# Splitting TensorE's unit in a two-pass attention kernel: the second first-score moves between the halves of the value pass

**Trace summary.** How to read it: one execution, slowest core, us unless ns; L and a number is a source line. 1 busy time by engine, 2 the same in 40 slices (tenths; PEclk the granted TensorE clock), 3 DMA queues, 4 the chain that set the end, 5 groups by cost and what they waited for, 6 DMA issues and landing times.

```text
span 583.2 us, 14658 instructions
## 1 busy us (share of the span) xinstructions
PE 494.9 (85%) x4178; PEld 349.9 (60%) x4178; DVE 388.0 (67%) x1257; ACT 321.6 (55%) x727; POOL 270.8 (46%) x526
## 2 busy tenths in 40 slices
PE   3667999999889999999899877998899999999900
PEld 2222455555555555555555444987699999999900
DVE  5558776787788778777877745457565655556346
ACT  1213777667766676767676667353345444454533
POOL 4445303445644563455435545253025666666620
PEclk9987999999999999999999999898899999999965
DMA  8272331342222212221232100002302222222157
GB/s 260 61 223 54 99 89 42 88 119 68 57 58 77 72 46 62 73 71 42 72 82 59 35 12 15 20 10 84 85 22 81 67 75 81 70 77 68 45 173 259
DMA packets 63100, 45.94 MB, mean 79 GB/s; under 512 B 8787, under 2 KB 58555, under 8 KB 63052
## 3 DMA queue, kind: packets, MB, share of 16 engines
q1 hardware_dynamic: 58508, 36.92, 22.5%
q0 software_dynamic: 4544, 8.44, 4.4%
HBM read 25.19 MB, written 20.78 MB: 79 GB/s over the span
## 4 chain that ended last, share of the span: by engine, by line
PE 41%; issue 22%; POOL 16%; DVE 9%; DMA 5%; SPq 3%; POOLq 2%; ACT 1%; DVEq 0%; ACTq 0%
PE ps L1090 15%; PE ps L1079 4%; PE ps L1080 4%; PE ps L1081 4%; PE ps L714 3%; POOL xrows L434 3%; DVE negmax L942 3%; PE ps L689 3%; PE ps L702 2%; POOL t L401 2%; POOL y L404 2%; POOL t L403 2%; POOL t L402 2%; DMA ka<-dk 1%; DMA xs<-L_attn_x 1%
## 5 line engine op out<-in xcount | busy, mean ns | idle before, releaser
L942 DVE TENSOR_REDUCE negmax<-ps 128x2 f32<-128x512 f32 x256 | 171.4, 680 | 69.8 <-PE ps L689 67.3
L499 ACT ACTIVATE probs<-ps 128x512 f32<-128x512 f32 x256 | 138.6, 595 | 46.4 <-PE ps L702 46.0
L689 PE MATMUL ps<-ka,qa 128*128 128x512 bf16 x256 | 89.0, 396 | 17.4 <-DVE negmax L942 9.9
L702 PE MATMUL ps<-qa,ka 128*128 128x256 bf16 x512 | 79.3, 274 | 6.6 <-DMA qa<-mT 6.0
L434 POOL DMA_INDIRECT xrows<-xrow,slot x64 | 63.7, 996 | 20.5 <-issue 20.5
L714 PE MATMUL ps<-probs,vx 128*32 128x256 f32 x1024 | 69.5, 385 | 0.0
L1310 POOL DMA_INDIRECT orows<-vx,probs x40 | 42.1, 1053 | 51.3 <-DVE vx L1248 41.2
L702 PEld LDWEIGHTS ps<-qa,ka 128*128 128x128 bf16 x512 | 45.2, 100 | 31.1 <-ACT probs L499 12.2
L401 POOL TENSOR_TENSOR t<-y 128x2 f32<-128x2 f32 x48 | 9.7, 202 | 111.4 <-DVE y L827 105.7
L689 PEld LDWEIGHTS ps<-ka,qa 128*128 128x128 bf16 x256 | 24.1, 98 | 55.0 <-DVE negmax L942 40.2
L1310 POOL DMA_INDIRECT orows<-vx,ka x38 | 39.8, 1046 | 21.4 <-DVE vx L1248 13.3
(11 more groups left out here) (206 smaller groups left out, 1130.7 us busy)
## 6 DMA issues: line engine op xcount, KB each, us to landing
qa<-dq SPq DMA_DIRECT2D x32, 128.0 KB, 2.1
ka<-dk SPq DMA_DIRECT2D x128, 32.0 KB, 1.9
probs<-xrows SPq DMA_DIRECT2D x20, 129.0 KB, 2.2
ka<-xrows SPq DMA_DIRECT2D x19, 129.0 KB, 2.2
dq<-qk_parts SPq DMA_DIRECT2D x16, 128.0 KB, 2.3
dk<-qk_parts SPq DMA_DIRECT2D x16, 128.0 KB, 2.4
w1f<-L_ffn_W SPq DMA_DIRECT2D x1, 2048.0 KB, 9.0
records<-L_ffn_W SPq DMA_DIRECT2D x8, 256.0 KB, 3.3
```

The lines of the kernel that those rows point to most:

```text
L499: nc.scalar.activation(probs[g % 2][:, 2 * (k % 2) + a, :, :].rearrange("p q t -> p (q t)"), ps_st[a], ACT.Exp).then_inc(s["exp_r"], 1)
L689: nc.tensor.matmul(ps_s1[q][:, :, :], qa[par][:, g, q * P:(q + 1) * P], ka[par][:, g, j:j + 2, :], start=True, stop=True).then_inc(s["s1_p ...
L702: last = nc.tensor.matmul(ps_st[a][:, q * S:(q + 1) * S], ka[bp][:, g, j, q * P:(q + 1) * P], qa[bp][:, g, :], start=True, stop=True)
L942: nc.vector.tensor_reduce(negmax[:, q, 2 * u:2 * u + 2], ps_s1[q], AX.X, ALU.max, negate=True).then_inc(s["max_r"], 1)
```

**Starting point.**

| | us |
|---|---|
| median of 3 runs | 582.91 (581.46 to 590.32) |
| the profiled execution's own time | 585.09 |
| its span | 583.2 |
| busy in the span: PE, DVE, ACT, POOL | 494.9, 388.0, 321.6, 270.8 |
| the loop with first scores | about 46 to 339 of the span |

**Computes.**

```python
q = _split_heads(x @ Wq.T, b, s)          # x is the normalised input
k = _split_heads(x @ Wk.T, b, s)
v = _split_heads(x @ Wv.T, b, s)
q_c = q - q.mean(axis=-1, keepdims=True)
k_c = k - k.mean(axis=-1, keepdims=True)
cov = jnp.einsum('bhqd,bhkd->bhqk', q_c, k_c) / d
q_var = (q_c * q_c).sum(axis=-1, keepdims=True) / (d - 1)
k_var = (k_c * k_c).sum(axis=-1, keepdims=True) / (d - 1)
var = jnp.einsum('bhqo,bhko->bhqk', q_var, k_var) / d
attn = jax.nn.softmax(cov + var, axis=-1)
out = jnp.einsum('bhqk,bhkd->bhqd', attn, v)
```

**Modification.** The work of a unit stays the same, and so do the waits with their semaphores and values and the other engines' programs. TensorE's order in a unit was: both first scores, step_a, both second scores, step_maxima, the whole value pass, step_b. It becomes: first score of half 0, step_a, second scores of head 0, first half of the value pass (in units that have one), first score of half 1, second scores of head 1, step_maxima, second half of the value pass, step_b. The wait for the group's exponentials (`exp_r`) moves up with the first half of the value pass.

```diff
--- before.py
+++ after.py
@@ -677,43 +677,60 @@
                     if not isinstance(i, int) or i == B - 2:
 
                         prev[:] = ("x2_r", i - 2), ("on_r", (i - 2) * G + 1), ("pos_r", i - 3)
-                    for u in range(UNITS):
-                        if has(i, 0):
-                            g = u // 2
-                            if u % 4 == 0:
-                                pe.wait_ge(s_ld[u // 4], LOADS * (i + 1))
-
-                            j = 2 * (u % 2)
-                            for q in range(QT):
-                                wait(pe, s["max_r"], QT * (UNITS * i + u - 1) + q + 1)
-                                nc.tensor.matmul(ps_s1[q][:, :, :], qa[par][:, g, q * P:(q + 1) * P], ka[par][:, g, j:j + 2, :],
-                                                 start=True, stop=True).then_inc(s["s1_ps"], 1)
-                        step_a(i, par, u)
+                    def first_scores(u, q):
+
+                        g, j = u // 2, 2 * (u % 2)
+                        if u % 4 == 0 and q == 0:
+                            pe.wait_ge(s_ld[u // 4], LOADS * (i + 1))
+                        wait(pe, s["max_r"], QT * (UNITS * i + u - 1) + q + 1)
+                        nc.tensor.matmul(ps_s1[q][:, :, :], qa[par][:, g, q * P:(q + 1) * P], ka[par][:, g, j:j + 2, :],
+                                         start=True, stop=True).then_inc(s["s1_ps"], 1)
+
+                    def second_scores(u, a):
+
                         b, k, lag = pass2_at(i, u)
-                        if has(i, lag):
-                            bp = (par + lag) % 2
-                            if k == 0:
-                                pe.wait_ge(s["mrow_in"], MROWS * (b + 1))
-                            for a in range(2):
-                                h = 2 * k + a
-                                g, j = h // HG, h % HG
-                                wait(pe, s["exp_r"], H * b + h - 1)
-                                for q in range(QT):
-                                    last = nc.tensor.matmul(ps_st[a][:, q * S:(q + 1) * S], ka[bp][:, g, j, q * P:(q + 1) * P], qa[bp][:, g, :], start=True, stop=True)
-                                last.then_inc(s["st_ps"], 1)
-                        step_maxima(i, par, u)
+                        bp = (par + lag) % 2
+                        if k == 0 and a == 0:
+                            pe.wait_ge(s["mrow_in"], MROWS * (b + 1))
+                        h = 2 * k + a
+                        g, j = h // HG, h % HG
+                        wait(pe, s["exp_r"], H * b + h - 1)
+                        for q in range(QT):
+                            last = nc.tensor.matmul(ps_st[a][:, q * S:(q + 1) * S], ka[bp][:, g, j, q * P:(q + 1) * P], qa[bp][:, g, :], start=True, stop=True)
+                        last.then_inc(s["st_ps"], 1)
+
+                    def heads(u, q):
+
                         b, g, lag = pv_at(i, u)
-                        if g is not None and has(i, lag):
-                            bp = (par + lag) % 2
+                        bp = (par + lag) % 2
+                        if q == 0:
                             if g == 0:
                                 pe.wait_ge(s["v_r"], b + 1)
                             pe.wait_ge(s["exp_r"], H * b + HG * (g + 1))
                             wait(pe, s["ot_r"], G * b + g)
-                            for q in range(QT):
-                                for j in range(HG):
-                                    last = nc.tensor.matmul(ps_pv[ROWS * j:ROWS * (j + 1), 0:S], vx[bp][:, q, HG * g + j, :], probs[g % 2][:, j, q, :],
-                                                            start=q == 0, stop=q == QT - 1, tile_position=(0, ROWS * j))
+                        for j in range(HG):
+                            last = nc.tensor.matmul(ps_pv[ROWS * j:ROWS * (j + 1), 0:S], vx[bp][:, q, HG * g + j, :], probs[g % 2][:, j, q, :],
+                                                    start=q == 0, stop=q == QT - 1, tile_position=(0, ROWS * j))
+                        if q == QT - 1:
                             last.then_inc(s["pv_ps"], 1)
+
+                    for u in range(UNITS):
+                        scores, again = has(i, 0), has(i, pass2_at(i, u)[2])
+                        values = pv_at(i, u)[1] is not None and has(i, pv_at(i, u)[2])
+                        if scores:
+                            first_scores(u, 0)
+                        step_a(i, par, u)
+                        if again:
+                            second_scores(u, 0)
+                        if values:
+                            heads(u, 0)
+                        if scores:
+                            first_scores(u, 1)
+                        if again:
+                            second_scores(u, 1)
+                        step_maxima(i, par, u)
+                        if values:
+                            heads(u, 1)
                         step_b(i, par, u)
                         for n in shared_here(i, u):
                             shared(n)
```

**Forecast.** TensorE was taken to bound the loop; per iteration -0.9 (stall) + 0.3 (mT) + 0.2 (exponentials) + 0.1 (cut) = -0.3 us, times 16 about -5 us, so 582.9 - 5 = 578 us. Range 564 to 592 us.

**Effect.** New time over old: 1.0164, so slower.

The changed kernel takes 592.96 us (median of 4, 591.23 to 593.42) against 583.29 us before: ratio 1.0164, 95% interval 1.0137 to 1.019. It is slower by about 10 us; the time lies just above the forecast range.

A forecast was written before the change was run, and what follows sets the result against it.

The forecast's parts named there:

- TensorE bounds the loop and only its stalls can pay: Loop, 19.3 us per iteration: TensorE's sequence is nearly unbroken and no work is removed, so only its stalls can pay.
- The cut of the value pass: Value pass of 1.07 us: four more switches per iteration between 32-column and full matmuls, perhaps 0.03 us each, 0.1 us together.
- The price named for the other side: Cut value pass: refill about 0.15 us, 0.6 us per iteration, plus binding exponentials; near 592 us; slower by over 2%: 0.14.
- The stall on the maxima: Second first-score at the unit's head waits for VectorE to reduce the bank; removing this saves near 0.9 us per iteration.
- The wait for mT grows by 0.3 us: mT transfer: the last half's maxima come later, so 0.3 us per iteration of the gain becomes a longer wait.
- The earlier wait for the exponentials: Value pass asks for its exponentials with one first-score less in front; adds perhaps 0.2 us in an iteration.
- The sum of the forecast: Loop, per iteration: -0.9 + 0.3 + 0.2 + 0.1 = -0.3 us, times 16 iterations about -5 us.

**Why the prediction was wrong.**

The main cause of the slower time is the cut of the value pass, and most of its price is a change of form. The pass runs on 32 columns of the array, the scores on both sides of each half on the full array. Each further change out and back holds TensorE for 0.24 us: two halves hold it for 0.57 us each instead of 1.00 us whole, and the entry gap of 0.10 us is paid twice. Four passes in an iteration make 4 x 0.24 = 0.96 us, 64 passes 15 us of TensorE's time, part of which is hidden. With only the cut made and both first scores left at the head of the unit the kernel took 594.83 us, with only the first-score moved 583.46 us, with both 592.96 us, and before 583.29 us.

That it is the change of form and not the interruption or the order: one small matmul between the halves of the pass in the old order made the kernel 589.57 us when it ran over the full array (pass of 1.25 us) and 582.29 us when it ran on 32 columns (pass of 1.02 us).
The Trainium skill, page TensorEngine Tiling (Array Packing), section Key Properties, says that changing the tiling mode, and not just the tile, drains TensorE. The traces here agree, at 0.24 us for out and back, and 0.02 us for a matmul put between without a change of form.

The rest comes from where the first half went. It stands ahead of the transposes of the maxima, which start a chain through ScalarE and a DMA (mT) of 4.4 to 4.6 us with or without the change; TensorE has 0.57 us less to do while the chain runs, and waits 0.56 us per iteration more at its end.

Step by step:

- TensorE bounds the loop and only its stalls can pay: this held in part. Time added to TensorE does show, but time taken from its stalls did not: with the first-score moved alone the stall on the maxima was gone and the kernel took 583.46 us, since other engines' chains end just behind it.
- The cut of the value pass costs 0.1 us per iteration, four switches of about 0.03 us: this step failed, and it decides the outcome. No run shows the 0.03 us; out and back once measured 0.24 us and the four of an iteration 0.96 us, so the term was put at a tenth of its size. The row of the whole pass (1.07 us, and 1.00 us to the next start) couldn't show it, but the gap of 0.10 us between the second scores and the pass stood in the trace of before. The price named for the other side, 0.15 us per pass and an end near 592 us, was closer, and still under the measured 0.24 us.
- The stall on the maxima, put at 0.9 us per iteration, is saved: the wait did go (5.5 us to 0.7 us in some 12 iterations), and the size was not too high, as the starts of the matmuls give some 1.2 us per iteration. But the saving isn't worth that. With the first-score moved alone the same wait went to nothing and the time stayed, as the wait for GpSimd's normalised rows (xrow) rose from 4.9 to 11.1 us and that for the load of the keys (`ka`) from 0.4 to 4.4 us. The forecast had taken back 0.3 us for the mT transfer only; the chains of the other engines took back all of it.
- The wait for mT grows by 0.3 us, because the maxima of the last half come later: too small, and for the wrong reason. It went from 3.6 to 10.3 us over 12 iterations, 0.56 us each, while the maxima lay ready 0.5 us before the transposes began. With the later first-score alone it was 2.8 us; with half of the pass ahead of the transposes 10.3 us; with the whole pass ahead 15.3 us. (The wait of before was also read a little high: 3.6 us over 12 iterations is 0.30 us each, not 0.33.)
- The earlier wait for the exponentials costs 0.2 us per iteration: near; the value pass waited for them 1.4 us over some 12 iterations, 0.12 us each. The 0.23 us that it was taken from were idle time of the weight load for the second scores, though; before, the value pass waited for no exponentials.

The sum of the forecast, -0.3 us per iteration, was therefore wrong in sign: 0.8 us more were measured (20.1 against 19.3 us). With 0.96 in place of 0.1 the same sum would give about +0.6 us per iteration and 592 us; that this meets the measured time is partly luck, as it still counts a saving that brought nothing and half of the growth at mT.

How the 0.96 us of the changes of form and the 0.56 us of the longer mT wait share out in the 0.8 us that were lost is not settled exactly: what TensorE does behind the transposes also covers the wait for mT. With the full-array matmul between the halves in the old order that wait fell to 0.4 us and hid part of the price. There, with nothing moved, the change of form alone made 7.3 us of the kernel's time, against the ten that the whole change lost.

**What to carry to other kernels.**

Matmuls on a part of the array should stay in one run: count the changes between narrow and full forms per loop, and charge each further out and back with the distance from start to start in the trace (0.24 us here), since it is in no wait of the profile. A wait that is taken from a busy engine pays only until the next producer with a chain of its own; list what else the engine waits for in the loop before the gain is summed. Work that is moved ahead of the start of such a chain no longer covers it: half a pass of 0.57 us moved there came back as 0.56 us of waiting. To separate a cut from a move, interrupt the run in place with a tiny instruction of either form, and check for a control that it adds no change of form itself.

**What was not expected of the hardware.**

A change from 32-column to full-array matmuls and back cost 0.24 us although, with the small matmul between the halves, no wait for another engine stood between; the small matmul on 32 columns in the same place cost 0.02 us. Between the 8-column transposes and the 32-column pass no such gap shows: in the kernel before their starts interleave (the pass from 223.31, the last transpose at 223.36 us). The granted clock was full in these stretches, 1.00 from 100 to 340 us, so it is no matter of the clock.
